# A graph-attention layer with a small feed-forward block: the stage that makes the logits, rebuilt

## The chip, the cores and the metric

One Trainium2 chip; the program runs on one of its cores. The metric is the device time of one execution in microseconds (us). The kernel before takes 3972.03 us (median of three runs, 3969.85 to 3974.76).

## The reference

The graph has 10000 nodes with 768 features and 10000 edges (sorted by destination), plus one loop at each node. `x` is normalised per row, goes through two graph-attention layers, is added to `x`, and a small feed-forward block follows. The part that matters here is what the first layer needs before its softmax over edges:

```python
h = (x @ W).reshape(N, heads, d_out)               # x: layernormed, W1: 768 x 2048, 4 heads of 512
as_n = jnp.einsum('nhd,hd->nh', h, a_src)
ad_n = jnp.einsum('nhd,hd->nh', h, a_dst)
e = leaky_relu(as_n[src] + ad_n[dst], 0.2)         # then a softmax over the edges of each dst
```

`as_n` and `ad_n` are eight numbers per node. They equal the normalised row of `x` times a 768 x 8 matrix V with V[:, h] = sum over d of W1[:, h, d] a[h, d]. With mean m and root r = 1/sqrt(var + eps) of a row, the logits are r (x V - m sum(V)).

## The kernel before

The program is a sequence of stages, each a block with its own semaphores and a barrier at its end: constants, `stage_logits` (this one), `stage_softmax`, `stage_layers` (most of the time; TensorE full), a second softmax, extra rows, `stage_output`. Each engine has its own program, written out by hand; they meet at semaphores only. SyncE (queue SP) issues nearly all DMAs, in order.

`stage_logits` makes a table of N rows with ten numbers: eight logits, mean and root. It also does two side jobs (class `FirstWeights`): it splits W1 into a high and a low f16 part after finding a power-of-two scale (class `Scales`), and it counts, for each of 200 windows of 50 nodes, how many edges have a smaller destination.

First VectorE makes V: for each of six blocks of 128 rows of W1 and each of eight columns one multiply-and-reduce over 512 (L339, 48 of them). Then 20 strips of 500 nodes follow; a strip is 125 partitions by NT = 4 tiles by 768 columns. `x` has NB = 4 buffers. Per strip s:

- SP loads strip s+4 once strip s has been turned and its variance taken, and stores the table of strip s-2.
- VectorE: `statistics(s+1)` (eight bn_stats, L281, four aggregates, eps added, L287), `finish(s-2)` (L306 to L315: mean times column sum, copies of mean and root, subtract, scale), `refine(s+1)` (a Newton step on GpSimd's rough root, L293 to L296), then `first.beside(s)`, the side jobs: in strips 2 to 11 one comparison of 128x1580 and one reduction (L560, L563), in 13 and 14 the maxima of W1 (L543), in 15 the scale, in 17 to 19 the four low parts (L555).
- GpSimd: `rough_rstd`, one power of 125x4 (L262).
- TensorE turns the four tiles (six transposes each, L386), into two PSUM buffers; behind tile 0 it computes `dots(s-1)`: six f32 matmuls of V (128x8) with 128x500 (L394), output 8 rows; before tile 2 it waits for the lines of s-1 and for `finish(s-2)` to have read the PSUM bank; behind tile 2 it turns the 8 lines back to 125x8 per tile (L404).
- ScalarE copies each turned tile out of PSUM (L357), the lines behind tile 0 (L365), and in strips 16 to 19 makes one of four high parts (L591, 3072 columns). The low part i is made one strip later than the high part i, except the last.

In strip 1 TensorE sums V over its rows (L424). In SP's queue the order is: attention vectors, W1 in six parts, four strips, then b1 (2048 elements of 4 bytes, strided), dst and src.

Of the kernel before, what the change touches and what calls it, by code (L numbers as in the profile page):

```python
# [32 lines left out]
E = 10000  # L33
# [135 lines left out]
TW1 = 2 * HEADS + 2  # L169


def stage_logits(nc, c, io, dr):
# [3 lines left out]
    with ExitStack() as ctx:  # L176
        m = Mem(nc, ctx, "lgt")
        first = FirstWeights(nc, c, io, m)
# [4 lines left out]
        v1, vsum = m.sb("v1", [128, DC, 2 * HEADS]), m.sb("vsum", [TN, 2 * HEADS])  # L183
        x = m.sb("x", [TN, NB, NT, D])
        stats, mv = m.sb("stats", [TN, NT, 2, 6]), m.sb("mv", [TN, NB, NT, 2])
        ve, rough, rstd = (m.sb(n, [TN, NB, NT]) for n in ("ve", "rough", "rstd"))
        sq, spare, power = m.sb("sq", [TN, NT]), m.sb("spare", [1, 1]), m.sb("power", [TN, NT])
        xt = m.sb("xt", [128, 2, DC, SN])
        shift = m.sb("shift", [TN, NT, 2 * HEADS])
        table = m.sb("table", [TN, NB, NT, TW1])  # L190
        pt = [m.ps(f"pt{i}", [128, 2, 512]) for i in range(2)]
        pl = [m.ps(f"pl{i}", [2 * HEADS, SN]) for i in range(2)]
        pd = m.ps("pd", [TN, NT, 2 * HEADS])
        pv = first.bank[0:TN, 0:2 * HEADS]
        lines = m.sb("lines", [2 * HEADS, 2, SN])
        weights, v_chain, vsum_done, vsum_ready, init = (m.sem(n) for n in ("weights", "v_chain", "vsum_done", "vsum_ready", "init"))
        w1_in = [m.sem(f"w1_in{k}") for k in range(DC)]
        xin, stored = ([m.sem(f"{n}{b}") for b in range(NB)] for n in ("xin", "stored"))
        held, chain, var_ready, pow_ready, rstd_ready = (m.sem(n) for n in ("held", "chain", "var_ready", "pow_ready", "rstd_ready"))
        turned, xt_ready, dots_done, lines_ready, turned_back, table_chain, shifted, table_ready = (m.sem(n) for n in (  # L200
            "turned", "xt_ready", "dots_done", "lines_ready", "turned_back", "table_chain", "shifted", "table_ready"))
# [4 lines left out]
        def rounds(eng, step):  # L206

            for s in range(NS):
                step(s, s % NB, s // NB)
# [6 lines left out]
        def _(sp):  # L216
# [9 lines left out]
            def store(s, b):  # L226
                hold(table_ready, s + 1)
                for lo, hi in row_parts(TN):
                    sp.dma_start(t_rows[s, lo:hi], table[lo:hi, b].rearrange("p t w -> p (t w)")).then_inc(stored[b], 16)

            def step(s, b, j):
                if within(s + NB):
                    hold(turned, NT * s + NT)
                    hold(var_ready, s + 1)
                    load(s + NB, b)
                if within(s - 2):
                    store(s - 2, (b - 2) % NB)
# [9 lines left out]
            store(NS - 2, NB - 2)  # L247
            store(NS - 1, NB - 1)
            for b in range(NB):
                sp.wait_ge(stored[b], 32 * NJ)  # L250

        @block.gpsimd
        def _(pool):
            nc.gpsimd.memset(power[:], -0.5).then_inc(init, 1)
            first.gpsimd(pool)
            pool.wait_ge(init, 1)

            def rough_rstd(u, b):
                pool.wait_ge(var_ready, u + 1)
                if within(u, NB):  # L260
                    pool.wait_ge(rstd_ready, u + 1 - NB)
                nc.gpsimd.tensor_tensor(rough[:, b], ve[:, b], power[:], ALU.pow).then_inc(pow_ready, 1)  # L262

            def step(s, b, j):
                if within(s + 1):
                    rough_rstd(s + 1, (b + 1) % NB)

            rough_rstd(0, 0)
            rounds(pool, step)

        @block.vector
        def _(dve):
            PER = 2 * NT + NT + 3

            def statistics(u, b, j):

                q = Chain(dve, chain, PER * u)
                dve.wait_ge(xin[b], 32 * (j + 1))
                for t in range(NT):
# [4 lines left out]
                for t in range(NT):  # L284
                    q.put(nc.vector.bn_aggr(mv[:, b, t], stats[:, t].rearrange("p a b -> p (a b)")))
                q.wait()
                nc.vector.tensor_scalar(ve[:, b], mv[:, b, :, 1], EPS, None, ALU.add).then_inc(var_ready, 1)  # L287

            def refine(u, b):

                q = Chain(dve, chain, PER * u + 3 * NT)
                dve.wait_ge(pow_ready, u + 1)
                q.link(nc.vector.tensor_tensor(sq[:], rough[:, b], rough[:, b], ALU.mult))  # L293
                q.link(nc.vector.tensor_tensor(sq[:], sq[:], ve[:, b], ALU.mult))
                q.link(nc.vector.tensor_scalar(sq[:], sq[:], -0.5 * SX, 1.5 * SX, ALU.mult, ALU.add))
                nc.vector.tensor_tensor(rstd[:, b], rough[:, b], sq[:], ALU.mult).then_inc(rstd_ready, 1)  # L296

            def finish(s, b, j):

                q = Chain(dve, table_chain, s)  # L300
                dve.wait_ge(rstd_ready, s + 1)
                if within(s, 1):
                    dve.wait_ge(table_ready, s)
                if within(s, NB):
                    dve.wait_ge(stored[b], 32 * j)
                q.put(nc.vector.tensor_tensor(shift[:], mv[:, b, :, 0:1].broadcast_to([TN, NT, 2 * HEADS]),  # L306
                                              vsum[:].rearrange("p (a h) -> p a h", a=1).broadcast_to([TN, NT, 2 * HEADS]),
                                              ALU.mult))
                nc.vector.tensor_copy(table[:, b, :, 2 * HEADS], mv[:, b, :, 0])
                nc.vector.tensor_copy(table[:, b, :, 2 * HEADS + 1], rstd[:, b])  # L310
                q.wait()
                dve.wait_ge(turned_back, s + 1)
                nc.vector.tensor_tensor(shift[:], pd[:], shift[:], ALU.subtract).then_inc(shifted, 1)
                dve.wait_ge(shifted, s + 1)
                nc.vector.scalar_tensor_tensor(out=table[:, b, :, 0:2 * HEADS], in0=shift[:], scalar=1.0 / SX,  # L315
                                               in1=rstd[:, b].rearrange("p (t a) -> p t a", a=1).broadcast_to([TN, NT, 2 * HEADS]),
                                               op0=ALU.mult, op1=ALU.mult).then_inc(table_ready, 1)

            def step(s, b, j):
                if within(s + 1):  # L320
                    statistics(s + 1, (b + 1) % NB, j + (b + 1) // NB)
                if within(s - 2):
                    finish(s - 2, (b - 2) % NB, j - (b < 2))
                if within(s + 1):
                    refine(s + 1, (b + 1) % NB)
                first.beside(dve, s)

            first.vector(dve)
            ch = Chain(dve, v_chain)
            dve.wait_ge(weights, 32)  # L330
            for k in range(DC):
                dve.wait_ge(w1_in[k], 16)
                for side, a in ((0, adst), (1, asrc)):
                    for h in range(HEADS):
                        cols = slice(h * HID, h * HID + HID)
                        at = side * HEADS + h
                        if ch.n >= 2:
                            dve.wait_ge(v_chain, ch.n - 1)
# [3 lines left out]
            statistics(0, 0, 0)  # L342
            refine(0, 0)
            dve.wait_ge(vsum_done, 1)
            nc.vector.tensor_copy(vsum[:], pv).then_inc(vsum_ready, 1)
            dve.wait_ge(vsum_ready, 1)
            rounds(dve, step)
            finish(NS - 2, NB - 2, NJ - 1)
            finish(NS - 1, NB - 1, NJ - 1)

        @block.scalar
        def _(act):
# [14 lines left out]
            def step(s, b, j):  # L367
                for t in range(NT):
                    copy_turned(s, b, t)
                    if t == 0 and within(s, 1):  # L370
                        copy_lines(s - 1, (b - 1) % NB)
                first.high(act, s)

            rounds(act, step)
# [3 lines left out]
        def _(pe):  # L378
# [22 lines left out]

            def turn_back(s, b):
                for t in range(NT):
                    ins = pe.transpose(pd[:, t], lines[:, b % 2, TN * t:TN * t + TN], c.ident[0:2 * HEADS, 0:2 * HEADS])  # L404
                ins.then_inc(turned_back, 1)

            def step(s, b, j):
                for t in range(NT):
                    if t == 2 and within(s, 1):
                        lines_there(s - 1)  # L410
                    turn(s, b, t, j)
                    if t == 0 and s == 1:
                        vector_sums()
                    if t == 0:
                        first.tensor(pe, s)
                    if t == 0 and within(s, 1):
                        dots(s - 1, (b - 1) % NB)
                    if t == 2 and within(s, 1):
                        turn_back(s - 1, (b - 1) % NB)

            def vector_sums():
                pe.wait_ge(v_chain, 2 * HEADS * DC)
                for k in range(DC):
                    ins = pe.matmul(pv, c.ones[:, 0:TN], v1[:, k], start=(k == 0), stop=(k == DC - 1))  # L424
                ins.then_inc(vsum_done, 1)

            rounds(pe, step)
# [1771 lines left out]
```

## Time and profile before

| what | value |
| --- | --- |
| median of the runs shown | 3972.03 us |
| profiled execution's own time | 3967.15 us |
| its span, first to last instruction | 3965.3 us |
| TensorE (PE) busy | 3598.7 us, 91% |
| VectorE (DVE) busy | 2478.2 us, 62% |
| ScalarE (ACT) busy | 1532.1 us, 39% |
| GpSimd (POOL) busy | 731.6 us, 18% |
| mean granted TensorE clock | 0.962 of full |

The logits stage takes the first 250 us of the span. The page's 40 slices are 99 us each, so the stage is the first two and a half; in them VectorE is busy for 8, 9 and 7 tenths. A share of busy time says nothing of which engine the others wait for; that is read from the order of time. A "busy" matmul record is counted from its start to its modelled end, and records overlap, so the distance of two starts is the better measure of what one costs. The granted clock has two levels, 1.00 (2.4 GHz) and 0.50 (1.2 GHz); a value between is a mean over a stretch.

### The profile page before, as it was taken

Reading aid. Unit: us, or ns where it says so; the run is one execution under the profiler, and the core shown is the slowest. Engines: PE = TensorE matmul, PEld = TensorE weight load, DVE = VectorE, ACT = ScalarE, POOL = GpSimd, SP = SyncE. Lnnn points to the kernel's source line nnn. Section 1 sums busy time; section 2 is a strip of 40 time slices with the busy share of each in tenths; the row PEclk is TensorE's granted clock in tenths of the full one; section 3 lists DMA queues with packets and bytes.
Section 4 is the critical chain, followed back from the end, with each engine's and each line's share of the span. In section 5 each row is a group of like instructions: output and inputs, shape, how many; then the busy total and the mean of one; then the engine's idle time right before and its main releaser. Section 6 shows DMA issues by size and latency. Waiting matters only on the chain. (4 is left out here: it accounts for less than half of the span.)

```text
span 3965.3 us, 67763 instructions
## 1 busy us (share of the span) xinstructions
PE 3598.7 (91%) x21977; PEld 2139.8 (54%) x21978; DVE 2478.2 (62%) x5637; ACT 1532.1 (39%) x2497; POOL 731.6 (18%) x1253
## 2 busy tenths in 40 slices
PE   5844399999999999999999999999999996499998
PEld 3321255655665565566566556556655654266665
DVE  8979755565465455556546555655655535699998
ACT  2323244344344334334434433443443334244444
POOL 0037300000000000000000000000100000277766
PEclk9977699999999999999999999999999998699999
DMA  8530111111211111111121111111111100378887
GB/s 228 153 98 4 43 42 46 41 52 38 61 38 41 51 41 43 46 42 52 39 60 37 42 49 41 46 41 47 51 38 58 38 28 11 93 232 241 238 240 219
DMA packets 146206, 302.31 MB, mean 76 GB/s; under 512 B 83695, under 2 KB 83774, under 8 KB 141710
## 3 DMA queue, kind: packets, MB, share of 16 engines
q1 hardware_dynamic: 117531, 205.18, 17.7%
q0 software_dynamic: 27168, 92.72, 8.5%
q8 instruction: 198, 3.24, 0.3%
q14 instruction: 134, 1.10, 0.2%
q10 hardware_dynamic: 1175, 0.07, 0.0%
HBM read 260.43 MB, written 93.94 MB: 89 GB/s over the span
## 5 line engine op out<-in xcount | busy, mean ns | idle before, releaser
L1607 PE MATMUL lay_pm<-w,lay_gh 128*128 128x512 f16 x2560 | 903.4, 378 | 0.0
L1573 PE MATMUL lay_pm<-lay_zh,w1h 128*128 128x500 f16 x1920 | 718.5, 374 | 4.3 <-issue 4.1
L1575 PE MATMUL lay_pm<-lay_zh,w1l 128*128 128x500 f16 x1920 | 718.5, 374 | 0.0
L1574 PE MATMUL lay_pm<-lay_zl,w1h 128*128 128x500 f16 x1920 | 718.5, 374 | 0.0
L1608 PE MATMUL lay_pm<-w,lay_gh 128*128 128x258 f16 x2560 | 699.4, 273 | 0.0
L1221 POOL DMA_INDIRECT lay_raw<-in_x_dram,lay_idx x190 | 196.4, 1034 | 2468.1 <-PE lay_pz L1539 1590.7
L1481 ACT ACTIVATE lay_ex<-lay_pm,b1c,scale 128x500 f32<-128x500 f32 x320 | 245.6, 767 | 811.1 <-PE lay_pm L1575 806.5
L1607 PE MATMUL lay_pm<-w,lay_gl 128*128 128x512 f16 x1280 | 483.9, 378 | 0.0
L1380 DVE TENSOR_SCALAR lay_ex<-lay_ex,scale 128x500 f32<-128x500 f32 x320 | 153.6, 480 | 464.8 <-ACT lay_ex L1481 462.1
L1472 ACT ACTIVATE lay_rows_hi<-lay_raw,lay_bias,lay_scale 128x768 f16<-128x768 f32 x190 | 194.8, 1025 | 619.2 <-DMA lay_raw<-in_x_dram,lay_idx 619.2
L1607 PEld LDWEIGHTS lay_pm<-w,lay_gh 128*128 128x128 f16 x2560 | 250.7, 98 | 281.4
L1464 ACT ACTIVATE lay_zh<-lay_pz 128x400 f16<-128x400 f32 x600 | 297.8, 504 | 230.3 <-PE lay_pz L1539 226.5
L1336 DVE SCALAR_TENSOR_TENSOR lay_zl<-lay_pz,lay_zh 128x400 f16<-128x400 f32 x600 | 308.1, 566 | 118.6 <-ACT lay_zh L1464 118.4
L1295 DVE TENSOR_SCALAR lay_raw<-lay_raw,lay_mean,lay_scale 128x768 f32<-128x768 f32 x190 | 128.8, 678 | 362.0 <-ACT lay_rows_hi L1472 361.5
L1608 PE MATMUL lay_pm<-w,lay_gl 128*128 128x258 f16 x1280 | 349.8, 273 | 0.0
L1537 PE MATMUL lay_pz<-lay_ah,lay_rows_hi 128*128 128x200 f16 x1200 | 300.7, 251 | 16.1 <-POOL lay_gl L1233 5.6
L1573 PEld LDWEIGHTS lay_pm<-lay_zh,w1h 128*128 128x128 f16 x1920 | 195.6, 102 | 215.2 <-issue 10.9
L1575 PEld LDWEIGHTS lay_pm<-lay_zh,w1l 128*128 128x128 f16 x1920 | 187.7, 98 | 217.7 <-issue 0.8
L1538 PE MATMUL lay_pz<-lay_al,lay_rows_hi 128*128 128x200 f16 x1200 | 300.8, 251 | 0.0
L1574 PEld LDWEIGHTS lay_pm<-lay_zl,w1h 128*128 128x128 f16 x1920 | 187.6, 98 | 203.1 <-issue 0.7
L1382 DVE SCALAR_TENSOR_TENSOR lay_y<-lay_ex,scale,lay_y 128x500 f32<-128x500 f32 x320 | 236.5, 739 | 78.7 <-ACT lay_y L1483 78.4
L1539 PE MATMUL lay_pz<-lay_ah,lay_raw 128*128 128x200 f16 x1140 | 283.9, 249 | 0.0
(346 smaller groups left out, 5633.3 us busy)
## 6 DMA issues: line engine op xcount, KB each, us to landing
x<-in_x_dram SPq DMA_DIRECT2D x20, 1500.0 KB, 6.9
out_x<-x SPq DMA_DIRECT2D x100, 288.0 KB
out_own<-h SPq DMA_DIRECT2D x100, 288.0 KB
out_dram<-out_x SPq DMA_DIRECT2D x100, 288.0 KB
lgt_x<-in_x_dram SPq DMA_DIRECT2D x20, 1344.0 KB
h<-lay_h SPq DMA_DIRECT2D x80, 336.0 KB
w<-in_L_gnn_W_dram SPq DMA_DIRECT2D x6, 1024.0 KB, 13.3
sm_wraw<-in_L_gnn_W_dram SPq DMA_DIRECT2D x16, 384.0 KB, 9.5
```

What stands on the lines that cost most here:

```text
L1336: nc.vector.scalar_tensor_tensor(out=window_shape(zl, k, i), in0=pz[k][:, 0:2 * HEADS * WN].rearrange("p (k n) -> p k n", n=WN), scalar=1. ...
L1382: nc.vector.scalar_tensor_tensor(out=y[:, k % 2], in0=ex[:, k % 2], scalar=c.scale[:, 10:11], in1=y[:, k % 2], op0=ALU.add, op1=ALU.max).t ...
L1464: nc.scalar.activation(window_shape(zh, k, i), pz[k][:, 0:2 * HEADS * WN].rearrange("p (k n) -> p k n", n=WN), ACT.Copy, scale=1.0 / SA).t ...
L1481: nc.scalar.activation(ex[:, k % 2], p, ACT.Exp, bias=c.b1[:, k:k + 1], scale=c.scale[:, 8:9])\
L1537: pe.matmul(o, high, flat(ah), start=True, stop=False)
L1538: pe.matmul(o, high, flat(al), start=False, stop=False)
L1539: return pe.matmul(o, low, flat(ah), start=False, stop=True)
L1573: pe.matmul(o, c.w1h[:, d, cols], zh[:, d, h], start=(d == 0), stop=False)
L1574: pe.matmul(o, c.w1h[:, d, cols], zl[:, d, h], start=False, stop=False)
L1575: ins = pe.matmul(o, c.w1l[:, d, cols], zh[:, d, h], start=False, stop=(d == DC - 1))
L1607: pe.matmul(oa[:], x[:, k, nodes], wt[:, k, 0:512], **go)
L1608: ins = pe.matmul(ob[:, 0:D + 2 - 512], x[:, k, nodes], wt[:, k, 512:D + 2], **go)
```

## The change

- **Dots in column groups.** V gets 32 columns (eight used, the rest zero), and the matmul of block k writes output rows 32(k mod 4) to 32(k mod 4)+31: blocks 0 and 4 share group 0, 1 and 5 share group 1. The lines are 128 rows; the turn back is a matmul with `pick`, a 128x8 matrix that sums the four groups.
- **Centred V.** The column sums are subtracted from V once (`center`), so `finish` is one instruction, and dots wait for it.
- **Roots on GpSimd**, seven small linked operations. Mean and variance go straight into the table, which has a place for every strip (no buffers).
- **Edges** are counted by ScalarE (a Sign of 128x200 per column of dst, 79 in all, 49 of them ahead of strip 1, then three per strip) and TensorE (one matmul with a vector of ones per Sign, summed in PSUM).
- **Scale.** The bound on W1 is now the largest sum of squares of a row (six Squares on ScalarE, with the early Signs) and its root to a power of two, instead of maxima.
- **W1's parts**: 12 instead of 4, one per strip from strip 8 on; high part and low part i in the same strip.
- **Order of loads**: dst, src, b1, strip 0, attention vectors, W1, strips 1 to 3. Statistics and turn of strip 0 are done ahead of the rest.

```diff
@@ SyncE
+            first.sync(sp)                       # dst, src, b1
+            load(0, 0)
             for tile, src in ((asrc, "a1_src"), (adst, "a1_dst")):
                 sp.dma_start(tile, ...)
             for k in range(DC):
                 sp.dma_start(w1[:, k], ...)
-            for b in range(NB):
+            for b in range(1, NB):
                 load(b, b)
-            first.sync(sp)
@@ GpSimd, per strip
+                pool.wait_ge(var_ready, s + 1)
+                q.link(nc.gpsimd.tensor_tensor(ve[:], table[:, s, :, TW1 - 1], eps[:], ALU.add))
+                q.link(nc.gpsimd.tensor_tensor(rough[:], ve[:], power[:], ALU.pow))
...
+                nc.gpsimd.tensor_tensor(table[:, s, :, TW1 - 1], rough[:], sq[:], ALU.mult).then_inc(rstd_ready, 1)
@@ VectorE
+            def finish(s):
                 dve.wait_ge(rstd_ready, s + 1)
                 dve.wait_ge(turned_back, s + 1)
+                nc.vector.scalar_tensor_tensor(out=table[:, s, :, 0:2 * HEADS], in0=pd, scalar=1.0 / SX,
+                                               in1=table[:, s, :, TW1 - 1:TW1].broadcast_to([TN, NT, 2 * HEADS]),
                                                op0=ALU.mult, op1=ALU.mult).then_inc(table_ready, 1)
             def step(s, b, j):
                 if within(s + 1):
                     statistics(s + 1, (b + 1) % NB, j + (b + 1) // NB)
+                if s == 0:
+                    center()
                 if within(s - 2):
-                    finish(s - 2, (b - 2) % NB, j - (b < 2))
-                if within(s + 1):
-                    refine(s + 1, (b + 1) % NB)
+                    dve.wait_ge(turned_back, s - 1)
+                    first.scaling(dve, s)
+                    finish(s - 2)
                 first.beside(dve, s)
@@ ScalarE
             def step(s, b, j):
                 for t in range(NT):
                     copy_turned(s, b, t)
+                    if t == 0:
                         copy_lines(s - 1, (b - 1) % NB)
+                    if t == 1:
+                        first.signs(act, s)
                 first.high(act, s)
@@ TensorE
                 for k in range(DC):
-                    ins = pe.matmul(pl[b % 2][:], v1[:, k], xt[:, b % 2, k], start=(k == 0), stop=(k == DC - 1))
+                    g = k % GROUPS
+                    ins = pe.matmul(pl[b % 2][DOTS * g:DOTS * g + DOTS, :], v1[:, k], xt[:, b % 2, k],
+                                    start=(k < GROUPS), stop=(k + GROUPS >= DC))
             def lines_there(s):
                 pe.wait_ge(lines_ready, s + 1)
                 if within(s, 1):
-                    pe.wait_ge(shifted, s)
+                    pe.wait_ge(table_ready, s)
             def turn_back(s, b):
                 for t in range(NT):
-                    ins = pe.transpose(pd[:, t], lines[:, b % 2, TN * t:TN * t + TN], c.ident[0:2 * HEADS, 0:2 * HEADS])
+                    ins = pe.matmul(pd[:, t], lines[:, b % 2, TN * t:TN * t + TN], pick[:], start=True, stop=True)
@@ FirstWeights
+    EARLY, RING, LATER = 49, 10, 3
+    PARTS, FIRST_PART = 12, 8
+    def begin(self, act, w1_in):
+        act.wait_ge(self.steps, 4)
+        for k in self.columns(0):
+            if k % 8 == 0 and k // 8 < DC:
+                act.wait_ge(w1_in[k // 8], 16)
+                self.nc.scalar.activation(self.c.w1h[:, k // 8], self.w1[:, k // 8], ACT.Square,
+                                          accum_out=self.squares[:, k // 8:k // 8 + 1]).then_inc(self.squared, 1)
+            self.sign_of(act, k)
+    def sign_of(self, act, k):
+        if k >= self.RING:
+            act.wait_ge(self.summed, k + 1 - self.RING)
+        self.nc.scalar.activation(self.sign[:, k % self.RING], self.thr[:], ACT.Sign, bias=self.minus[:, k:k + 1])\
+            .then_inc(self.signs_ready, 1)
+    def count(self, pe, s):
+        for k in self.columns(s):
+            pe.wait_ge(self.signs_ready, k + 1)
+            pe.matmul(self.pw, self.one[:], self.sign[:, k % self.RING], start=(k == 0), stop=(k == EC - 1))\
+                .then_inc(self.summed, 1)
     def beside(self, dve, s):
...
+        if s >= self.FIRST_PART:
+            for i, hi, lo, raw in part_pieces(*self.flat, self.raw, self.PARTS):
+                if i == s - self.FIRST_PART:
                     dve.wait_ge(self.hi, i + 1)
                     nc.vector.scalar_tensor_tensor(out=lo, in0=raw, scalar=self.c.scale[:, 0:1], in1=hi, op0=ALU.mult,
                                                    op1=ALU.subtract).then_inc(self.lo, 1)
     def high(self, act, s):
+        if s < self.FIRST_PART:
+            return
+        act.wait_ge(self.scales.scale_ready, 1)
+        for i, hi, lo, raw in part_pieces(*self.flat, self.raw, self.PARTS):
+            if i == s - self.FIRST_PART:
+                self.nc.scalar.activation(hi, raw, ACT.Copy, scale=self.c.scale[:, 0:1]).then_inc(self.hi, 1)
```

## Rows read from the trace of the kernel before

**Rows 1.** Busy time by stretch: us, then each engine, clock, DMA share, GB/s.

```profile
50.00:52.00 2.00, 2.00 (x11) 0.76 (x8) 1.96 (x7) 0.58 (x1) 0.00 (x0) 1.00 0.35 12
...
100.00:150.00 50.00, 44.28 (x203) 20.20 (x202) 46.07 (x126) 18.31 (x25) 5.03 (x5) 1.00 0.62 160
180.00:190.00 10.00, 6.91 (x23) 2.58 (x24) 9.35 (x23) 2.12 (x4) 1.01 (x1) 0.90 0.64 156
190.00:200.00 10.00, 10.00 (x35) 4.90 (x34) 9.93 (x12) 2.74 (x4) 0.00 (x0) 0.76 0.59 156
```

**Rows 2.** Groups of instructions, first 262 us: count, busy us, mean ns, idle before.

```profile
L394 PE MATMUL lgt_pl<-lgt_xt,lgt_v 128*8 128x500 f32 x240 | 108.3, 602 | 4.4 <-ACT lgt_xt L357 4.4
L281 DVE BATCH_NORM_STATS2 lgt_stats<-lgt_x 125x6 f32<-125x384 f32 x160 | 75.5, 544 | 0.5
...
L563 DVE TENSOR_REDUCE lgt_before<-lgt_edges 128x20 f32<-128x1580 f32 x10 | 18.0, 1799 | 0.3
...
L555 DVE SCALAR_TENSOR_TENSOR w1l<-w,scale,w1h 128x3072 f16<-128x3072 f32 x4 | 13.7, 3415 | 8.0 <-ACT w1h L591 8.0
...
L591 ACT ACTIVATE w1h<-w,scale 128x3072 f16<-128x3072 f32 x4 | 11.4, 2842 | 0.0
...
L424 PE MATMUL lgt_bank<-lgt_v,ones 128*125 128x8 f32 x12 | 2.7, 358 | 1.7 <-DVE lgt_v L339 1.7
```

**Rows 3.** Order of time, strip 17 (start us, duration us, instruction, idle before).

```profile
215.47 5.20 PE L394 MATMUL lgt_pl<-lgt_xt,lgt_v 128*8 128x500 f32 x12 [0.25 <-ACT lgt_xt L357]
...
220.59 1.60 PE L386 MATMUL lgt_pt<-ident,lgt_x 125*128 125x125 f32 x12
220.70 0.58 ACT L365 ACTIVATE lgt_lines<-lgt_pl 8x500 f32<-8x500 f32 x1 [1.85 <-PE lgt_pl L394]
...
222.12 0.60 PE L404 MATMUL lgt_pd<-ident,lgt_lines 8*125 8x8 f32 x4
...
222.65 1.50 PE L386 MATMUL lgt_pt<-ident,lgt_x 125*128 125x125 f32 x12
223.30 3.77 DVE L281 BATCH_NORM_STATS2 lgt_stats<-lgt_x 125x6 f32<-125x384 f32 x8
223.55 0.80 ACT L357 ACTIVATE lgt_xt<-lgt_pt 128x750 f32<-128x750 f32 x1 [0.52 <-PE lgt_pt L386]
224.24 2.84 ACT L591 ACTIVATE w1h<-w,scale 128x3072 f16<-128x3072 f32 x1
...
224.40 5.20 PE L394 MATMUL lgt_pl<-lgt_xt,lgt_v 128*8 128x500 f32 x12 [0.25 <-ACT lgt_xt L357]
...
227.57 0.17 DVE L287 TENSOR_SCALAR lgt_ve<-lgt_mv 125x4 f32<-125x4 f32 x1
```

**Rows 4.** Order of time, the stage's last table row.

```profile
249.79 0.19 DVE L315 SCALAR_TENSOR_TENSOR lgt_table<-lgt_shift,lgt_rstd 125x32 f32<-125x32 f32 x1
```

**Rows 5.** Order of time, the start of the stage.

```profile
12.10 0.69 DVE L339 CUSTOM_DVE_ANT_0 w1l<-w,w1l 128x512 f32<-128x512 f32 x1 [9.37 <-DMA w<-in_L_gnn_W_dram]
12.35 1.48 SPq L511 DMA_DIRECT2D b1c<-in_L_gnn_b_dram  x1
...
13.87 37.45 SPq L515 DMA_DIRECT2D dsts<-in_dst_dram  x1
...
41.50 3.77 DVE L281 BATCH_NORM_STATS2 lgt_stats<-lgt_x 125x6 f32<-125x384 f32 x8
...
44.25 7.04 PE L394 MATMUL lgt_pl<-lgt_xt,lgt_v 128*8 128x500 f32 x12
```

**Rows 6.** Order of time, strip 14: a turn behind an idle of TensorE.

```profile
189.07 1.48 PE L386 MATMUL lgt_pt<-ident,lgt_x 125*128 125x125 f32 x6 [2.98 <-issue]
```

**Rows 7.** Groups of instructions elsewhere that resemble added ones.

```profile
L783 ACT ACTIVATE sm_one<-sm_apart 128x384 bf16<-128x384 f32 x27 | 14.1, 523 | 0.8
L783 ACT ACTIVATE sm_one<-sm_apart 128x128 bf16<-128x128 f32 x1 | 0.3, 310 | 0.0
...
L1906 POOL TENSOR_TENSOR out_rough<-out_ve,out_power 100x1 f32<-100x1 f32 x100 | 73.7, 737 | 7.8
L1905 POOL TENSOR_TENSOR out_ve<-out_mv,out_eps 100x1 f32<-100x1 f32 x100 | 41.7, 417 | 40.8 <-DVE out_mv L2015 38.7
```

More of the change, by code:

```diff
@@ L169 @@
 TW1 = 2 * HEADS + 2
+DOTS = 32
+GROUPS = 128 // DOTS
+BF16 = mybir.dt.bfloat16
 def stage_logits(nc, c, io, dr):
@@ L188, in stage_logits @@
+        ve, rough, sq = (m.sb(n, [TN, NT]) for n in ("ve", "rough", "sq"))
+        eps, power, minus, plus = (m.sb(n, [TN, NT]) for n in ("eps", "power", "minus", "plus"))
         xt = m.sb("xt", [128, 2, DC, SN])
-        shift = m.sb("shift", [TN, NT, 2 * HEADS])
-        table = m.sb("table", [TN, NB, NT, TW1])
+        table = m.sb("table", [TN, NS, NT, TW1])
         pt = [m.ps(f"pt{i}", [128, 2, 512]) for i in range(2)]
-        pl = [m.ps(f"pl{i}", [2 * HEADS, SN]) for i in range(2)]
-        pd = m.ps("pd", [TN, NT, 2 * HEADS])
@@ L200, in stage_logits @@
-        turned, xt_ready, dots_done, lines_ready, turned_back, table_chain, shifted, table_ready = (m.sem(n) for n in (
-            "turned", "xt_ready", "dots_done", "lines_ready", "turned_back", "table_chain", "shifted", "table_ready"))
+        pl = [m.ps(f"pl{i}", [128, SN]) for i in range(2)]
+        pd = shared[0:TN, 0:NT * 2 * HEADS].rearrange("p (t h) -> p t h", t=NT)
+        pv = shared[:, 64:64 + 2 * HEADS]
+        lines = m.sb("lines", [128, 2, SN])
+        weights, v_chain, vsum_done, v_ready, init = (m.sem(n) for n in ("weights", "v_chain", "vsum_done", "v_ready", "init"))
@@ L202, in stage_logits @@
+        w1_in = [m.sem(f"w1_in{k}") for k in range(DC)]
+        xin, stored = [m.sem(f"xin{b}") for b in range(NB)], m.sem("stored")
+        held, chain, picks, var_ready, newton, rstd_ready = (m.sem(n) for n in (
+            "held", "chain", "picks", "var_ready", "newton", "rstd_ready"))
+        turned, xt_ready, dots_done, lines_ready, turned_back, table_ready = (m.sem(n) for n in (
+            "turned", "xt_ready", "dots_done", "lines_ready", "turned_back", "table_ready"))
         block = ctx.enter_context(nc.Block())
@@ L204, in stage_logits, with rounds @@
         t_rows = dr.logit1.rearrange("(s p t) w -> s p (t w)", p=TN, t=NT)
-        def rounds(eng, step):
-            for s in range(NS):
+        def rounds(eng, step, begin=0):
+            for s in range(begin, NS):
                 step(s, s % NB, s // NB)
@@ L284, in statistics @@
                 for t in range(NT):
[L285 to L296, printed above, removed]
@@ L298, in finish @@
-            def finish(s, b, j):
-                q = Chain(dve, table_chain, s)
-                dve.wait_ge(rstd_ready, s + 1)
[L302 to L311, printed above, removed]
+                    ins = nc.vector.bn_aggr(table[:, u, t, 2 * HEADS:TW1], stats[:, t].rearrange("p a b -> p (a b)"))
@@ L369, in step @@
                     copy_turned(s, b, t)
-                    if t == 0 and within(s, 1):
+                    if t == 0:
                         copy_lines(s - 1, (b - 1) % NB)
+                    if t == 1:
+                        first.signs(act, s)
                 first.high(act, s)
-            rounds(act, step)
+            for t in range(NT):
+                copy_turned(0, 0, t)
+            first.begin(act, w1_in)
+            rounds(act, step, 1)
             copy_lines(NS - 1, NB - 1)
@@ L408, in step @@
                 for t in range(NT):
-                    if t == 2 and within(s, 1):
+                    if t == 2:
                         lines_there(s - 1)
                     turn(s, b, t, j)
-                    if t == 0 and s == 1:
-                        vector_sums()
                     if t == 0:
+                        dots(s - 1, (b - 1) % NB)
+                    if t == 2:
                         first.tensor(pe, s)
-                    if t == 0 and within(s, 1):
-                        dots(s - 1, (b - 1) % NB)
-                    if t == 2 and within(s, 1):
                         turn_back(s - 1, (b - 1) % NB)
+                    if t == 3:
+                        first.count(pe, s)
             def vector_sums():
-                pe.wait_ge(v_chain, 2 * HEADS * DC)
+                pe.wait_ge(v_chain, 1 + 2 * HEADS * DC)
                 for k in range(DC):
-                    ins = pe.matmul(pv, c.ones[:, 0:TN], v1[:, k], start=(k == 0), stop=(k == DC - 1))
+                    ins = pe.matmul(pv, c.ones[:], v1[:, k, 0:2 * HEADS], start=(k == 0), stop=(k == DC - 1))
                 ins.then_inc(vsum_done, 1)
-            rounds(pe, step)
+            for t in range(NT):
+                turn(0, 0, t, 0)
+            first.count(pe, 0)
+            vector_sums()
+            pe.wait_ge(picks, GROUPS - 1)
+            pe.wait_ge(v_ready, 1)
+            rounds(pe, step, 1)
             dots(NS - 1, NB - 1)
@@ L434, with part_pieces @@
 PIECES = 4
-def part_pieces(hi, lo, raw):
-    step = raw.shape[1] // PIECES
-    for i in range(PIECES):
+def part_pieces(hi, lo, raw, pieces=PIECES):
+    step = raw.shape[1] // pieces
+    for i in range(pieces):
         at = slice(i * step, i * step + step)
```

228 lines of the change are left out of this document (114 added, 114 removed).

## The prediction

> **What bounds the kernel now.** I read the busy time by stretch first. While the strips of the first stage run, VectorE is 92% busy, TensorE 89%, the DMA engines 62%, and TensorE's clock is granted in full [rows 1]. So VectorE paces the middle of this stage, with TensorE close behind. The groups of instructions say with what: per strip eight bn_stats of 0.54 us and, in ten strips, an edge reduction of 1.80 us and a comparison of the same size beside it [rows 2]. The order of time says what bounds a strip once VectorE has less to do, in the last four: dots begin at 215.47 and again at 224.40, 8.93 us apart. 5.20 of these are the dots, and 3.73 are a chain over two engines: copy of the lines, turn, turn back, turn, copy by ScalarE [rows 3]. The stage's last table row is written at 249.8 us [rows 4]. Everything behind it (the 3700 us that TensorE fills) is the same program after the change, so I take it as shifted by whatever the end of this stage shifts, and sum up to that end only.
>
> **Start of the stage.** Before, the weights' reduction starts at 12.10 (DMA of both attention vectors and the first part of W1) and takes 29.4 us for 48 instructions, to 41.50; dots follow at 44.25 [rows 5]. After, dst, src, b1 and strip 0 are ahead of W1 in the same queue. Strip 0 is 500 rows of 3 KB, 1.54 MB. The stage moves 160 GB/s at 62% of the engines, 258 at all of them, so 5.9 us. b1 comes in 2048 elements of 4 bytes: its issue alone takes 1.48 us and the next copy's issue is held 37.45 us, until 51.3 [rows 5]. In the last 2 us of that the engines move only 12 GB/s [rows 1], so its elements cost 1.5 to 5 us; I take 2.5, as most of the 37 us is x traffic ahead of it. dst and src, 1.5 (0 to 3). The reduction then runs from 12.1+5.9+2.5+1.5 = 22.0 to 51.4. It hides the statistics of strip 0, the turn of strip 0, the six Squares and the first 49 Signs. A Sign of 128x200 lies between 0.31 (128x128) and 0.52 (128x384) [rows 7]: 0.37, and 49 with six Squares of 2048 columns (2.0 us, two thirds of the 2.84 of a 3072 one [rows 2]) are 30 us beside 29.4: just hidden, and 1 to 2 us of it could show. Behind the reduction stand statistics of strip 1 (4.25 us from 223.30 to the aggregate's end [rows 3]) and center (0.3): 56.0. The column sums (2.7 us, six matmuls of 0.45 [rows 2, 5]) fit beside them. TensorE has then been near idle, so I let it begin at half clock (1.2 GHz), as the first dots did (7.04 against 5.20 us [rows 3, 5]): a turn of 1.3, and 2.7 us lost until the clock is back. Dots begin in effect at 60.0, where the kernel before had 44.25. The order of loads costs 16 us at the start.
>
> **Strips 0 to 8.** VectorE now has 4.25+0.2 us per strip (edges, shift, copies, refine gone), GpSimd seven small operations of 0.4 to 0.75 us [rows 7], under 5.3 us in all and used two strips later, so hidden; were they not, the excess over a strip would show. Signs: three per strip, 1.0 us, lie between two of ScalarE's copies, in time that TensorE's turn back takes. DMA needs 5.9 per strip. So the chain of rows 3 decides: dots D plus 3.73. The turn back becomes a real f32 matmul with two weight loads per tile, eight instead of four; four cost 0.53 [rows 3], so +0.53 (bounds 0 and +1.4, its duration if each costs as those of the column sums, 0.22). Counting matmuls and the change of array shape add 0.2 (0 to 0.6). Rest 4.46.
> D is what the trace can't show: no instruction here has output rows that start at 32. Each f32 matmul is two recorded instructions of 0.433 (12 in 5.20). Bounds: four groups entirely side by side, two rounds, 4 x 0.433 = 1.73; nothing side by side, 5.20. I take the case between: issue in order, so a group's second half waits for its own first half and blocks those behind; only the second half of k overlaps the first half of k+1: 7 x 0.433 = 3.03. A strip is 7.5 us; eight are 60. Dots of strip 8 start at 120.0.
> The Trainium skill (TensorE: Matmul & The Clock Gate, Part 3: Packing small matmuls) has three column tiles of 512 columns running 2.38 times as fast as one after the other, and says that matmuls start and end in strict order; by the first figure D would be 2.2, by the second with the two halves 3.0. No row here shows either. TensorEngine Tiling (Array Packing), Key Properties, in the Trainium skill says that changing the tiling mode drains the engine, which speaks against the change, twice per strip; that is the drain that I could not read off.
>
> **Strips 8 to 18, where the gain goes.** The high part of W1 is now made by ScalarE at the end of step s, and the low part by VectorE in the same step s (before: one step later, except for the last). VectorE is in order: the low part waits for the high one, statistics(s+2) stand behind it, finish(s-1) behind those, and TensorE's turn 2 of step s+1 waits for finish(s-1), through table_ready. From the end of ScalarE's fourth copy: high part of 1024 columns 1.03 (a third of 2.84, plus fixed cost, begun 0.11 early), low part 1.23 (3.42 for 3072), statistics 4.25, finish and hand-overs 0.3: 6.8. Then turn 0.77, turn back 1.06, turn to copy 0.90, copy 0.80 [rows 3]: 10.35 us at full clock. The dots (3.03) lie beside and no longer matter: their cover is VectorE's chain. TensorE idles 2.9 us in each such strip. At 189.07 an idle of 2.98 us ended with the clock at half (0.90 and 0.76 granted in the two stretches; a turn of six then took 1.48 [rows 1, 6]). At half clock the last part of the chain is 1.4+1.8+1.55+0.8, and the strip 12.4. An idle of this size may or may not lower it; I take 11.0, a third of the way. Ten such strips: 110. The last two steps, window starts and tail (7.5+0.4+5.3): 13.2.
>
> **Sum.** 120.0+110+13.2 = 243.2 against 249.8: -6.6 us. The profiled execution takes 3967.15, span 3965.3; it becomes 3960.5. The median shown, 3972.03, is 4.9 above the profiled one; so 3965.5 for the median after.
>
> **Rivals.** All times as medians.
> A: the four groups run entirely side by side. D 1.73; nine strips are 1.3 shorter (-11.7) and the tail 1.3, but the idle per slow strip becomes 4.2 us and the clock is half for most of it (11.9 each, +9): -10.6, 3961.5. For it: the halves of one group are the only order constraint, and the skill's figure above. Against: that constraint.
> B, slower: nothing overlaps, D stays 5.20. Nine strips and the tail 2.17 more (+21.7), while the slow strips have no idle left and stay at 10.35 (-6.5): +8.6, 3980.5. It decides from D above 4.3 on. For it: f32 is everywhere two passes of loading and streaming here, and no row shows two at once.
> C: groups pair, but the clock is half through all ten slow strips (12.4 each, +14): +7.4, 3979.5. For it: the idle of this size in rows 6 ended so; against: the work behind each idle is dense.
> D: VectorE's wait for the high part doesn't bind, since I misjudge how far it runs ahead; the slow strips take 7.5: -41.6, 3930.5. Against: the order of finish behind statistics behind the low part is in the program.
>
> **Chances.** Forecast 0.42, A 0.28, B 0.17, C 0.07, D 0.06. A measurement of this kernel tells 0.2%, 8 us, from no change. Within each case I allow 5 us for the start (b1, dst, Signs) and the turn back. Faster by more than that: 0.35 of the forecast's cases (0.15), 0.65 of A (0.18), D: 0.39. Slower: 0.6 of B, 0.4 of C: 0.13. Same: 0.48. Range 3951 to 3980; it leaves out D and the ends of B and C. The forecast's own range is 3959 to 3972.
>
> **What would show it.** First reduction at 22 and last at 51; first dots near 58. Dots of strips 1 to 8 at 7.5 us intervals (6.2: A; 9.6: B), records of different groups with overlapping times. From strip 9 on intervals of 10.3 to 12.4, VectorE idle before the low part on ScalarE's high part, TensorE's turn waiting on the table's STT. Turn back four times 0.26. Clock at half in part of 110 to 230. Wrong would be: intervals under 9 us after strip 9 (D), a start later than 62, or a difference that lies beyond the first stage.

## The result, and the profile of the changed kernel

The changed kernel takes 3947.83 us (median of 5 runs, 3941.32 to 3954.05), the kernel before in the same session 3974.76 (5 runs, 3969.85 to 3979.70). The ratio is 0.9934 with a 95% interval of 0.9918 to 0.9950: 26.9 us faster, where 6.6 were forecast, and 3.2 us outside the low end of the range. The profiled execution takes 3951.36 us, its span 3949.6.

The last table row of the first stage lands at 227.4 us, before at 250.0 (its write starts at 249.79 [rows 4]): 22.6 us of the gain are in this stage. Behind it the program takes 3722.2 us in this trace and 3715.3 in that of before; over nine traces of this case, all with the same program there, it lies between 3711.9 and 3722.2, in no order that follows the change. I read the 22.6, which the interval of the ratio (20 to 33 us) holds, as the effect, and the rest as that scatter. The traced execution of the kernel before (3967.15 us) is moreover shorter than each of its 23 other executions on record, so that a median less this trace's stage moves by more than the stage does.

Busy time by stretch (columns as in [rows 1]), changed kernel:

```profile
65.00:115.00 50.00, 45.77 (x355) 29.06 (x353) 32.12 (x108) 36.96 (x64) 15.16 (x48) 1.00 1.00 239
115.00:165.00 50.00, 37.02 (x204) 26.70 (x205) 27.20 (x88) 21.02 (x29) 10.99 (x35) 0.75 0.55 136
165.00:215.00 50.00, 34.65 (x217) 22.64 (x216) 27.77 (x77) 23.38 (x30) 10.39 (x32) 0.84 0.40 95
```

The stage has two halves. In the first TensorE is 92% busy at the full clock, VectorE has fallen from 92% [rows 1] to 64%, and the DMA engines are full. In the second every engine is less busy, VectorE too, and the clock is granted at 0.75 and 0.84: no engine is the bound there, a chain of waits is. What ended the idle time is in the groups and in the waits. The groups (columns as in [rows 2]), first 250 us:

```profile
L387 PE MATMUL lgt_pt<-ident,lgt_x 125*128 125x125 f32 x480 | 80.9, 322 | 49.3 <-issue 33.7 <-DMA lgt_x<-in_x_dram 14.9 <-ACT lgt_xt L353 0.3
...
L291 DVE BATCH_NORM_STATS2 lgt_stats<-lgt_x 125x6 f32<-125x384 f32 x160 | 75.5, 545 | 20.9 <-DMA lgt_x<-in_x_dram 20.9
...
L397 PE MATMUL lgt_pl<-lgt_xt,lgt_v 128*32 128x500 f32 x240 | 44.1, 698 | 0.9 <-ACT lgt_xt L353 0.9
...
L589 ACT ACTIVATE lgt_sign<-lgt_thr,lgt_minus_dst 128x200 bf16<-128x200 f32 x79 | 29.4, 449 | 0.0
...
L270 POOL TENSOR_TENSOR lgt_rough<-lgt_ve,lgt_power 125x4 f32<-125x4 f32 x20 | 20.2, 1009 | 1.6
...
L620 DVE SCALAR_TENSOR_TENSOR w1l<-w,scale,w1h 128x1024 f16<-128x1024 f32 x12 | 15.4, 1284 | 56.5 <-ACT w1h L652 56.5
...
L652 ACT ACTIVATE w1h<-w,scale 128x1024 f16<-128x1024 f32 x12 | 13.6, 1135 | 0.0
```

The 240 records of the dots hold TensorE for 44.1 us, before for 108.3 [rows 2], though one record lasts longer (698 ns against 602): they lie over each other. And VectorE stands idle for 56.5 us ahead of the low part, waiting for ScalarE's high part. The waits, stage only (waiting instruction, releaser, total us, times, longest):

```profile
DVE w1l L620 <- ACT w1h L652: 56.5, 12, 6.3
...
PE lgt_pt L387 <- issue: 33.7, 13, 3.8
...
DVE lgt_stats L291 <- DMA lgt_x<-in_x_dram: 20.9, 6, 8.8
```

Order of time (start, duration, instruction, idle before), changed kernel: the start of the reduction, a strip of the first half (dots 65.43, next ones at 71.57), two small matmuls of the scale two strips later (81.05), a strip of the second (206.90, next at 217.09), the end:

```profile
22.18 0.69 DVE L340 CUSTOM_DVE_ANT_0 w1l<-w,w1l 128x512 f32<-128x512 f32 x1 [2.96 <-issue]
...
65.43 1.87 PE L397 MATMUL lgt_pl<-lgt_xt,lgt_v 128*32 128x500 f32 x12
...
67.23 1.62 PE L387 MATMUL lgt_pt<-ident,lgt_x 125*128 125x125 f32 x12
...
71.57 1.87 PE L397 MATMUL lgt_pl<-lgt_xt,lgt_v 128*32 128x500 f32 x12
...
81.05 0.38 PE L508 MATMUL lgt_shared<-lgt_diag,ones 4*128 4x4 f32 x2
...
206.45 1.14 ACT L652 ACTIVATE w1h<-w,scale 128x1024 f16<-128x1024 f32 x1
...
206.90 2.47 PE L397 MATMUL lgt_pl<-lgt_xt,lgt_v 128*32 128x500 f32 x12
...
207.62 1.28 DVE L620 SCALAR_TENSOR_TENSOR w1l<-w,scale,w1h 128x1024 f16<-128x1024 f32 x1 [4.72 <-ACT w1h L652]
...
208.82 3.77 DVE L291 BATCH_NORM_STATS2 lgt_stats<-lgt_x 125x6 f32<-125x384 f32 x8
...
212.97 0.14 DVE L302 SCALAR_TENSOR_TENSOR lgt_table<-lgt_shared,lgt_table 125x32 f32<-125x32 f32 x1
...
213.22 0.83 PE L387 MATMUL lgt_pt<-ident,lgt_x 125*128 125x125 f32 x6 [3.05 <-issue]
...
213.88 0.94 PE L409 MATMUL lgt_shared<-lgt_pick,lgt_lines 128*125 128x8 f32 x8
...
214.68 2.48 PE L387 MATMUL lgt_pt<-ident,lgt_x 125*128 125x125 f32 x12
...
215.94 0.80 ACT L353 ACTIVATE lgt_xt<-lgt_pt 128x750 f32<-128x750 f32 x1 [1.06 <-PE lgt_pt L387]
...
217.09 2.50 PE L397 MATMUL lgt_pl<-lgt_xt,lgt_v 128*32 128x500 f32 x12
...
227.19 0.19 DVE L302 SCALAR_TENSOR_TENSOR lgt_table<-lgt_shared,lgt_table 125x32 f32<-125x32 f32 x1 [1.31 <-PE lgt_shared L409]
```

A strip of the first half has its dots in 1.80 us (start to the next turn's start) where [rows 3] has 5.12. The strip of the second half shows the whole chain in the rows of three engines: high part, low part (VectorE had waited 4.72 us), statistics, the table row, and only then TensorE's turn, after an idle of 3.05 us; the clock falls to 1.2 GHz behind such idles (the dots take 2.47 instead of 1.87 and the long turn 2.48). From the start of one strip's dots to the next, strips 1 to 7: 6.13, 6.13, 6.46, 6.13, 6.14, 6.62, 6.94 us; then ten slow strips (8 to 17) of 9.9 to 12.7, mean 10.7; the last 6.4.

Set beside the kernel before, the 22.6 us come about so: dots begin 13.2 us later (57.41 for 44.25), strips 0 to 7 take 52.6 us for 84.2, strips 8 to 17 take 107.1 for 104.9, and from the dots of strip 18 to the end it is 10.3 for 16.7. The ten slow strips thus gain nothing over the kernel before, although their dots are short.

### The profile page after: what moved, and what is told of

The parts are those of the page before. It is cut to its first block and busy times, and to the rows that moved or that the text cites. A ratio compares the mean times of both kernels' runs of the same rounds, so it can differ in the third digit from the quotient of the medians.

```text
span 3949.6 us, 68088 instructions
## 1 busy us (share of the span) xinstructions
PE 3571.4 (90%) x22134; PEld 2154.7 (55%) x22135; DVE 2411.8 (61%) x5450; ACT 1569.9 (40%) x2596; POOL 756.1 (19%) x1376
## 6 DMA issues: line engine op xcount, KB each, us to landing
sm_wraw<-in_L_gnn_W_dram SPq DMA_DIRECT2D x16, 384.0 KB, 10.3
```

## The experiments

The seven runs came in two sets, each on one chip with its own runs of the kernel before. The column "stage" is the end of the last table row in the profiled execution; "moved" is the median (or the one run) less the median of the kernel before on the same chip (3974.76 of 5 runs for after; of 9 runs each, 3972.21 for again, low_later, one_group and two_groups, and 3973.58 for filler, low_later_one_group and best). "Slow strips" are strips 8 to 17, given by their mean where no range stands.

| run | stage us | typical strip, 1 to 7 | strips 8 to 17 | time us | moved |
|---|---|---|---|---|---|
| before | 250.0 | 9.9 | 10.5 | 3974.76 | |
| after | 227.4 | 6.13 | 10.7 | 3947.83 | -26.9 |
| again | 228.6 | 6.13 | 10.8 | 3945.94 (4 runs) | -26.3 |
| low_later | 187.5 | 6.13 | 5.8 to 6.6, one 12.9 | 3905.75 (5 runs) | -66.5 |
| one_group | 253.8 | 9.55 | 10.1 | 3971.66 (1 run) | -0.5 |
| two_groups | 241.2 | 7.07 | 11.1 | 3961.10 (1 run) | -11.1 |
| filler | 219.8 | 6.13 | 9.9 | 3933.46 (1 run) | -40.1 |
| low_later_one_group | 246.4 | 9.55 | 9.4 to 9.6 | 3969.24 (1 run) | -4.3 |
| best | 183.3 | 6.13 to 7.1 | 5.8 to 6.7 | 3903.55 (5 runs) | -70.0 |

The stage's end moves as the time does, within the scatter of single runs (the kernel before alone spreads over 13 us in nine of them); in all eight rows of changed kernels the time moves 0.7 to 9.9 us further down than the stage's end, as it would when the one trace of the kernel before is of a short execution. So verdicts below go by the stage's end and by the strips.

**again.** The changed kernel unaltered.

> The changed kernel once more, as it is. The stage of logits should end at 227.4 us again (within 0.5), dots 6.1 us apart up to strip 8 and 10.2 to 12.7 behind it. The time should lie in 3941 to 3954. If the stage that makes the output differs from the 558 us of the first profile (548 in the kernel before), that part of the difference between two profiles is no effect of the change.

Measured: 3945.94 us (3940.29 to 3951.52), ratio 0.9929 (0.9914 to 0.9944); stage 228.6. The result repeats, and the stage's end repeats within 1.2 us (0.5 was expected). That is the yardstick for the differences that follow.

**low_later.** The high part of each piece of W1 is made one strip earlier (strips 7 to 18) and the low part stays where it was, so that VectorE finds the high part ready.

```
-        if s < self.FIRST_PART:
+        if s < self.FIRST_PART - 1:
...
-            if i == s - self.FIRST_PART:
+            if i == s - self.FIRST_PART + 1:
```

> The high part of W1 one strip earlier (strips 7 to 18), the low part where it was. Theory 1 (the slow strips come from VectorE standing behind ScalarE's high part of the same strip, with statistics and finish behind it): strips 8 to 18 fall from 10.7 us to 6.2 to 6.9, limited by dots plus chain or by the loads, and the stage ends near 187 us instead of 227; the time falls by about 40 us. Theory 2 (the slow strips come from ScalarE's load, copies plus signs plus high part, or from DMA): the strips stay above 9 us and the time moves by less than 5 us.

Measured: 3905.75 us (3903.30 to 3907.69), ratio 0.9834 (0.9821 to 0.9847); stage 187.5, 40 us earlier than the changed kernel's. Groups, first 190 us:

```profile
L620 DVE SCALAR_TENSOR_TENSOR w1l<-w,scale,w1h 128x1024 f16<-128x1024 f32 x12 | 15.3, 1278 | 4.5 <-ACT w1h L652 4.5
```

The same twelve instructions with the same duration, but the idle before them is 4.5 us instead of 56.5. The ten slow strips become 5.8 to 6.6 us, but for one of 12.87. That one is in the order of time:

```profile
137.94 0.35 DVE L627 TENSOR_SCALAR lgt_row<-lgt_bank 1x200 f32<-1x200 f32 x1
...
142.94 0.25 DVE L643 CAST table<-lgt_total 1x201 int32<-1x201 f32 x1
...
143.12 1.26 DVE L620 SCALAR_TENSOR_TENSOR w1l<-w,scale,w1h 128x1024 f16<-128x1024 f32 x1
144.31 3.76 DVE L291 BATCH_NORM_STATS2 lgt_stats<-lgt_x 125x6 f32<-125x384 f32 x8
...
148.69 1.49 PE L387 MATMUL lgt_pt<-ident,lgt_x 125*128 125x125 f32 x6 [4.72 <-issue]
```

It is the same order once more: the window starts (a one-partition chain of small operations, 5.25 us on VectorE) stand ahead of the low part and the statistics in strip 13, and TensorE's turn waits 4.72 us for what is behind them. The wait chain of the slow strips is shown by this run: one strip of slack, no work removed, 40 us.

**one_group and two_groups.** All six matmuls of the dots in one group of output rows, or in two instead of four; the rest of the change stays.

```
-                    g = k % GROUPS
-                    ins = pe.matmul(pl[b % 2][DOTS * g:DOTS * g + DOTS, :], v1[:, k], xt[:, b % 2, k],
-                                    start=(k < GROUPS), stop=(k + GROUPS >= DC))
+                    ins = pe.matmul(pl[b % 2][0:2 * HEADS, :], v1[:, k, 0:2 * HEADS], xt[:, b % 2, k],
+                                    start=(k == 0), stop=(k == DC - 1))
... (one_group; the lines' copy and the turn back then take rows 0:8)
-                    g = k % GROUPS
+                    g = k % 2
-                                    start=(k < GROUPS), stop=(k + GROUPS >= DC))
+                                    start=(k < 2), stop=(k + 2 >= DC))
... (two_groups; copy and turn back take rows 0:64)
```

> Column groups undone: six matmuls of V (128x8) into the same 8 rows, lines of 8 rows, turn back with an 8x8 identity as an f32 matmul; all else as in the changed kernel. Theory 1 (four groups run side by side and this is what makes a strip 6.1 us): dots take 5.2 us, strips up to 8 are 9.5 us apart, and strips behind 8 stay at about 10.3, since their dots lie beside VectorE's chain; the stage ends about 30 us later, at 257. Theory 2 (the fast strips owe their pace to VectorE's lighter load alone): the strips stay near 6 to 7 us and the stage ends within 5 us of 227.

> Two column groups instead of four. Theory 1 (each group has its own order and nothing blocks across groups): three rounds of two half matmuls each, 6 x 0.433 = 2.6 us of dots, strips 0.87 longer than with four groups, 7.0 us. Theory 2 (matmuls issue in one order, so that a group's second half blocks those behind it, as in the forecast; the four starts within 20 ns seen in the trace would then be an artefact): 7 x 0.433 = 3.0 us of dots here, strips 7.4 us.

Measured: one_group 3971.66 us, stage 253.8, strips of 9.55; two_groups 3961.10, stage 241.2, strips of 7.07. The dots in the order of time, one_group:

```profile
68.97 5.20 PE L396 MATMUL lgt_pl<-lgt_xt,lgt_v 128*8 128x500 f32 x12
74.09 1.59 PE L387 MATMUL lgt_pt<-ident,lgt_x 125*128 125x125 f32 x12
```

and two_groups:

```profile
66.18 2.71 PE L397 MATMUL lgt_pl<-lgt_xt,lgt_v 128*32 128x500 f32 x12
68.82 1.61 PE L387 MATMUL lgt_pt<-ident,lgt_x 125*128 125x125 f32 x12
```

Start to next turn: 5.12 us for one group, 2.64 for two, 1.80 for four. The starts of the twelve records inside, read one by one, tell how: in one group one after the other, 0.42 us apart; in two groups six pairs, 0.42 apart; in four groups four at once, four 0.44 later, two at 0.86, two at 1.28. A group's own records start one after the other, and no group waits for another. The number of rounds is that of the longest queue of one group: 12, 6, 4 (six k's over four groups, two halves each). Strip minus dots is 4.43, 4.43 and 4.33 us: the dots' time alone sets the difference between these strips. With the groups undone the stage ends at 253.8, 3.8 us behind the kernel before, so the rest of the change brings the stage nothing by itself: its strips 0 to 17 are 9.7 us shorter together, and its dots begin 13.5 us later. What the groups would bring without the rest, where VectorE is 92% busy [rows 1], no run shows.

**filler.** Thirty bf16 matmuls (128x256) whose results nothing reads, ahead of TensorE's wait in strips 9 to 19, so that it isn't idle there.

```
+                    if t == 2 and s >= 9:
+                        for _ in range(30):
+                            pe.matmul(pl[b % 2][:, 0:256], first.fill[:, 0:128], first.fill[:], start=True, stop=True)
```

> The changed kernel with 30 matmuls of 128x256 bf16 (ones, into the PSUM buffer of the dots that is free then, results unused) in strips 9 to 19, where TensorE waits for the table. Theory 1 (the falls to 1.2 GHz in that idle time lengthen the slow strips, as the forecast priced with 0.65 to 1.55 us a strip): the clock stays granted in full, the slow strips come down from 10.7 to about 9.8 us (the shortest seen at full clock is 9.8 where VectorE's chain alone decides) and the stage ends near 219 instead of 227 to 229. Theory 2 (the falls lie beside the dots and cost nothing): the stage ends at 227 to 229 as before. If the fill itself delays TensorE, strips grow beyond 10.7.

Measured: 3933.46 us, stage 219.8, 7.6 and 8.8 earlier than the two runs of the changed kernel. Busy time by stretch:

```profile
115.00:165.00 50.00, 45.50 (x382) 33.82 (x380) 31.84 (x96) 24.63 (x34) 11.27 (x36) 1.00 0.61 157
165.00:215.00 50.00, 46.99 (x383) 35.48 (x382) 23.18 (x62) 24.25 (x31) 10.08 (x34) 0.97 0.26 65
```

The granted clock is 1.00 and 0.97 in place of 0.75 and 0.84, though more work is issued. Strips 8 to 17 are 9.9 us in the mean, seven of the ten 9.79 or 9.80, and VectorE's wait for the high part is nearly as long as in the changed kernel (53.1 us): the chain is untouched, and the half clock in it costs 0.8 us a strip, 8.1 in all. That the stage's end moves by 7.6 is in part chance: strip 8 begins 2.1 us earlier here, ahead of any added matmul, and the last strip, which holds thirty of them too, takes 8.9 us for 6.4. The Trainium skill (TensorE: Matmul & The Clock Gate, Why this matters for your kernels) says that one shouldn't leave TensorE idle for long between bursts of matmuls, as its clock then halves. These rows agree: the changed kernel's idles ahead of its turns, 3.8 us at most, are down to 1.5 here, and in strips 8 to 17 the clock falls only once, at the end of the longest strip (11.4 us, that of the window starts).

**low_later_one_group.** Both edits: the high part one strip earlier, and no column groups.

> Low part one strip after the high part, and column groups undone. Theory 1 (VectorE's wait covered the dots in strips 8 to 18, so groups were worth only 26 us in the changed kernel; without the wait the dots are on the path in all strips): strips 9.5 us throughout, the stage ends near 248, 60 us behind the 187.5 of the version with groups. Theory 2 (the groups' worth is the same with or without the wait): the stage ends near 214.

Measured: 3969.24 us, stage 246.4; strips of 9.54 to 9.78, then of 9.37. VectorE still waits for the high part at times,

```profile
DVE w1l L620 <- ACT w1h L652: 24.8, 11, 2.4
```

but no longer than 2.4 us at once, and strips 8 to 17 are no longer than dots and chain together (5.12 and 4.43), so these waits aren't on the path. So the groups bring 246.4 - 187.5 = 58.9 us where VectorE's wait doesn't bind, and 253.8 - 227.4 = 26.4 where it is there: in the ten slow strips it covers the dots, and in the changed kernel more than half of what the groups could bring is lost to it. And without groups, the earlier high part brings 7.4 us instead of 40.

**best.** low_later with the window starts moved from strip 13 to the last strip, the pieces of W1 one step earlier, and the DMA of b1 behind the load of strip 1.

```
-        if s == 13:
+        if s == NS - 1:
...
-    PARTS, FIRST_PART = 12, 8
+    PARTS, FIRST_PART = 12, 7
...
+                if b == 1:
+                    first.bias(sp)
... (bias is the DMA of b1, taken out of the first loads)
```

> High parts in strips 6 to 17, low parts in 7 to 18, the window starts in strip 19, where VectorE has no statistics and no part, and b1 queued behind strip 1. Theory 1 (the one strip of 12.9 us that is left, strip 13, is the window starts of 5 us standing ahead of statistics and finish; b1's small elements hold up strip 0 by 1 to 2.5 us): no strip above 7 us, first reduction near 20.5 instead of 22.2, stage ends near 179 to 181, time near 3898. Theory 2 (DMA is the bound of the whole stage once the wait is gone, at 6.4 us a strip): the strips after 13 that now take 5.78 become 6.4 and half of the 6.5 us saved at strip 13 is given back, stage ends at 184.

Measured: 3903.55 us (3898.16 to 3909.93), ratio 0.9819 (0.9804 to 0.9835); stage 183.3. The reduction starts at 20.61, where the seven other traces with the new order of loads have 21.48 to 22.56, and no strip behind strip 0 is over 7.1 us, so the 6.5 us of strip 13's excess are gone. Yet the stage ends only 4.2 us before low_later's. Busy time by stretch:

```profile
100.00:150.00 50.00, 44.91 (x354) 29.25 (x352) 41.33 (x113) 39.30 (x57) 24.95 (x56) 1.00 1.00 237
```

and the waits:

```profile
DVE lgt_stats L293 <- DMA lgt_x<-in_x_dram: 28.2, 15, 7.3
```

The DMA engines are full at 237 GB/s from 100 to 150 us and VectorE waits for x 15 times (6 times in the changed kernel). One strip of 1.54 MB takes 6.5 us at that rate, which is what these strips now take (6.2 to 6.7), and the two strips behind the last loads take 5.8. With the wait gone and the dots short, I read loading x as the bound of these strips, though no run loads less to test it. Dots begin 1.2 us earlier than in low_later and strip 13 is 6.2 shorter; of these 7.4 us the other strips give back 3.2. Each against the kernel before on its own chip, best is at 0.9819 and low_later at 0.9834, with intervals that overlap: best beats both kernels, but not measurably low_later.

## Why the prediction was wrong

The sum said 243.2 us for the end of the stage, against 227.4 measured. Its terms, forecast and measured:

| term | forecast | measured | difference |
|---|---|---|---|
| dots of strip 1 start | 67.5 | 65.4 | -2.1 |
| strips 1 to 7 | 52.5 | 44.6 | -7.9 |
| ten slow strips | 110.0 | 107.1 | -2.9 |
| last strip and tail | 13.2 | 10.3 | -2.9 |

**Start: right as a sum.** The reduction starts at 22.18 (forecast 22.0), first dots at 57.4 (near 58). Strip 0 took 8.02 us, 1.9 more than the next, where 2.7 was allowed for the clock. The order of loads costs what was said in total; of its terms b1 costs less than the 2.5 taken (0.9 to 2.0, the difference that taking it out of the way makes in best), and a strip of x more than 5.9 (below). A Sign lasts 449 ns, but eight of them take 2.91 us, so the 0.37 taken was right as their distance; they stayed hidden. GpSimd's seven operations (1.01 us and six of 0.20) never show up on the path.

**D, the length of the dots: the step that failed.** It reads "issue in order, so a group's second half waits for its own first half and blocks those behind"; "7 x 0.433 = 3.03". That a group's second half waits for its first is what the runs show; that it blocks those behind is false. Seven rounds would follow for two groups and for four alike, and the runs have six and four: blocked are only instructions of the same group. The dots take 1.80 us, rival A's 1.73 with its gap to the next turn. So the mechanism of this term was wrong, and not only its size. By the strips' lengths this one term accounts for 7 x 1.23 = 8.6 us of the strips 1 to 7, 1.2 of strip 0, and 2.5 of the two sets of dots in the last line: 12.3 of the 15.8 us. The bounds in the prediction, 1.73 and 5.20, are those of rivals A and B and hold it but for that gap; the value between them was chosen by an argument on queues that no row had shown. The Trainium skill's figure (TensorE: Matmul & The Clock Gate, Part 3: Packing small matmuls; 2.38 times for three column tiles) pointed the right way: four groups here are 5.20/1.87 = 2.8 times as fast as one and two groups 1.9 times. The Trainium skill's statement there that matmuls start and end in strict order, applied to the halves as the prediction did, pointed the wrong way: four records start together, and their four successors 0.44 us later.

**Rest of a strip: right.** 4.46 forecast, 4.33 measured (6.13 less 1.80). The drain that TensorEngine Tiling (Array Packing), Key Properties, in the Trainium skill speaks of isn't visible: the rest is 4.43 with one group and 4.33 with four; a cost that both have alike isn't excluded by these runs. That strips 1 to 7 took 44.6 and not 7 x 6.13 = 42.9 has two causes. Strip 3 (6.46) has two small matmuls of the scale ahead of its turn back (L508, 0.38 us), and it is 6.45 or 6.46 in every run with four groups. Strips 6 and 7 (6.62, 6.94) I read as late loads: at 239 GB/s a strip of x takes 6.4 us, not the 5.9 of the prediction, so the loads are about as long as the strips, and VectorE waits for x six times in the stage. No run takes these waits away.

**Slow strips: mechanism right, size nearly.** The chain was forecast at 10.35 at full clock, 12.4 at half, 11.0 taken. Measured are 9.79 with the clock held up (filler, typical strip; mean 9.9) and 10.7 without. In such a strip of filler the part from high part to finish is 6.75 for 6.8, turn and turn back are 0.67 and 0.80 for 0.77 and 1.06, and turn and copy by ScalarE 0.87 and 0.70 for 0.90 and 0.80. The clock costs 0.8 us a strip where 0.65 was allowed. The two misses are of opposite sign and cancel in part. The window starts stand in the sum with 0.4 us; VectorE needs 5.25 for them, and their strip in filler is 1.6 longer than its neighbours. Rival A priced these strips at 11.9, supposing that a shorter D means a longer idle and so a clock at half for most of the strip; the clock was low in part of each only, so A's mechanism for the dots came in, with a stage that ended 12 us ahead of A's own sum.

**B and C: false.** Dots of 5.20 us are seen only with the groups undone, where the stage ends at 253.8; and the clock is low in part of each slow strip, not through it (10.7 us for C's 12.4).

**D as a rival (the wait doesn't bind): false.** VectorE waits for 56.5 us; the prediction put the price of the wait at 35 (11.0 less 7.5, ten times), and taking it away brought 40.

**Beyond the stage.** Of the 26.9 us between the medians 22.6 are located. The remaining 4 can't be placed: the rest of the program took 6.9 us longer in the one trace and varies by 10 between traces of the same code. The range began at 3951, so the stage's 22.6 alone, taken off the 3972.03 of the prediction, would still have lain outside it, at 3949.4.

## What to carry to other kernels

When a small-output matmul is spread over column groups, price it by the longest queue of one group and no more, and check the bound by a run with one and two groups rather than by an argument on issue order. Before a part is sped up, look whether an in-order engine waits inside the same loop step for another engine's result: here that wait hid more than half of what the groups bring, and making the awaited piece one step earlier was worth more (40 us) than the whole change (22.6). And when both are gone, ask what is next at once: here, by the reading of the last run, the loads, at 6.4 us a strip against a compute chain of 6.13.

## What the runs showed of the hardware

- f32 matmuls in different column groups run side by side: 12 half instructions of 128x500 take 5.12 us in one group, 2.64 in two, 1.80 in four, in waves 0.42 to 0.44 apart.
- One idle of TensorE of 2.3 to 3.8 us per 10 us strip goes with a clock that is low in part of the strips: in the changed kernel it was at 1.2 GHz for instance in 150.1 to 156.9, 160.4 to 167.2 and 174.0 to 177.4 us, in full in between, behind idles of 3.6, 2.3 and 3.1 us that began at 145.8, 158.2 and 169.2. Thirty matmuls per strip in that idle time held it up, for 8 us of gain.
- GpSimd's power on 125x4 takes 1009 ns (in the kernel before, L262, 1015) and its other operations of this size 200 ns, against the 737 and 417 ns of power and addition on 100x1 in [rows 7]: the addition on more elements is the shorter one, so the time of such small operations can't be read off their size.
